# Delta by ScalarE's softplus in a Mamba block: one activation a block, and the first state's product block by block

**Profiler page.** One profiled execution on the slowest core, in us unless ns is written; L12 is line 12 of the kernel. 1 busy time (PEld: TensorE's weight loads), 2 busy tenths in 40 slices (PEclk: granted clock), 3 DMA queues, 4 the chain that ended last, 5 costly groups with the idle time before them and its releaser, 6 DMA issues. The chain is left out here.

```text
span 240.5 us, 3191 instructions; the slowest of 8 cores (236.0 to 240.5 us)
## 1 busy us (share of the span) xinstructions
PE 209.5 (87%) x1085; PEld 115.5 (48%) x1085; DVE 210.4 (88%) x344; ACT 184.2 (77%) x301; POOL 100.7 (42%) x58
## 2 busy tenths in 40 slices
PE   8999898189999799979988977799478999999994
PEld 2442244035445345435444543243234887877861
DVE  0799799997998979899999999968899999999922
ACT  2149999655998959997999899889987688977210
POOL 0200610655748584868786685662520110111100
PEclk9999769659999799999999999799959999999999
DMA  6783496204658759879899899962000000000002
GB/s 153 192 231 89 134 215 142 87 0 85 189 164 236 190 114 295 197 160 299 179 184 260 179 193 202 202 131 87 0 1 0 4 0 3 0 0 3 0 0 87
DMA packets 13119, 29.38 MB, mean 122 GB/s; under 512 B 4368, under 2 KB 4752, under 8 KB 13104
## 3 DMA queue, kind: packets, MB, share of 16 engines
q1 hardware_dynamic: 8160, 21.40, 31.2%
q0 software_dynamic: 2016, 7.60, 18.0%
q10 hardware_dynamic: 2928, 0.19, 0.9%
HBM read 22.60 MB, written 0.56 MB: 96 GB/s over the span
## 5 line engine op out<-in xcount | busy, mean ns | idle before, releaser
L873 PE MATMUL bank<-plane,table 128*128 128x512 fp8e4 (+1 forms) x432 | 101.4, 394 | 2.7 <-DVE plane L631 2.2
L326 POOL TENSOR_TENSOR h<-du,b_rows 128x2048 f32<-128x2048 f32 x15 | 68.1, 4538 | 47.3 <-DVE plane L631 30.0
L719 DVE TENSOR_TENSOR_SCAN h<-bank,h 128x512 f32<-128x512 f32 x64 | 73.9, 1206 | 7.8 <-ACT bank L413 7.8
L873 PEld LDWEIGHTS bank<-plane,table 128*128 128x128 f16 x432 | 43.5, 102 | 54.5 <-issue 10.8
L631 DVE TENSOR_SCALAR plane<-idx_s,side_mask 128x1024 uint16<-128x1024 uint16 (+1 forms) x108 | 46.5, 497 | 2.9 <-ACT idx_s L404 2.8
L413 ACT ACTIVATE bank<-delta,neg_a 128x512 f32<-128x512 f32 x64 | 41.9, 692 | 4.0 <-DVE h L719 4.0
L986 PE MATMUL bank<-xt_lo,w_gu 128*128 128x256 f16 (+1 forms) x176 | 38.6, 273 | 0.6 <-DVE xt_lo L836 0.6
L986 PE MATMUL bank<-xt_hi,w_gu 128*128 128x256 f16 (+1 forms) x176 | 38.6, 273 | 0.3
L943 PE MATMUL bank<-consts,h 128*128 128x128 f32 x128 | 21.9, 292 | 17.3 <-DVE h L719 17.0
L520 ACT ACTIVATE pair<-bit,lut_s,lut_d 128x512 f32<-128x512 int16 x42 | 30.7, 805 | 0.0
L392 ACT CAST w_gu<-bank 128x512 f16<-128x512 f32 (+1 forms) x44 | 24.6, 591 | 7.6 <-PE bank L873 7.6
(11 more groups left out here) (114 smaller groups left out, 205.5 us busy)
## 6 DMA issues: line engine op xcount, KB each, us to landing
idx_in<-in_idx_gu SPq DMA_DIRECT2D x20, 512.0 KB, 4.4
b_rows<-b_scratch SPq DMA_DIRECT2D x8, 512.0 KB, 5.5
acc_d<-y_part POOLq DMA_DIRECT2D x7, 512.0 KB, 6.9
z_t<-y_part POOLq DMA_DIRECT2D x6, 512.0 KB, 7.0
idx_in<-in_idx_dn SPq DMA_DIRECT2D x10, 256.0 KB, 6.1
xg_sb<-in_x_gate SPq DMA_DIRECT2D x1, 1024.0 KB, 5.6
idx_d<-in_idx_dn POOLq DMA_DIRECT2D x1, 768.0 KB, 9.1
idx_in<-in_idx_gu SPq DMA_DIRECT2D x2, 384.0 KB, 6.9
```

The lines of the kernel that those rows point to most:

```text
L326: pool.tensor_tensor(h[:, n % HSLOTS], du[:], b_rows[:, g % 2, n % GRP:n % GRP + 1, :].to_broadcast([P, ET, L]), ALU.mult).then_inc(S["db_ ...
L719: dve.tensor_tensor_scan(h[:, n % HSLOTS, et, :], decay_bank(n, et)[:], h[:, n % HSLOTS, et, :], 0.0, ALU.mult, ALU.add).then_inc(S["scan_ ...
L873: m = pe.matmul(bank[DEC_BANK[k % 3]][:, 0:w], table[:, b * PLANES + q, :], both[:, :, b], start=(q == 0 and b == 0), stop=(q == PLANES - ...
```

**Timings so far.**

| | before |
|---|---|
| median of three runs | 244.08 us |
| the profiled execution: its own time, its span | 242.64 us, 240.5 us |
| VectorE busy (DVE) | 210.4 us, 88% |
| TensorE busy (PE) | 209.5 us, 87% |
| ScalarE busy (ACT) | 184.2 us, 77% |
| GpSimd busy (POOL) | 100.7 us, 42% |

**Task.**

```python
delta = jax.nn.softplus(jnp.einsum('er,brl->bel', dt_proj_w, dt_lo) + dt_proj_b[None, :, None])
A = -jnp.exp(A_log)
def step(state, xs):
    d_t, B_t, C_t, u_t = xs
    dA = jnp.exp(d_t[..., None] * A)
    state = state * dA + (d_t * u_t)[..., None] * B_t[:, None, :]
    y_t = jnp.einsum('ben,bn->be', state, C_t)
    return (state, y_t)
...
y = y + D[None, :, None] * u
y = y * jax.nn.silu(z)
...
x = x + mamba(ctx_1024, layernorm(x))
x = x + ffn(layernorm(x))        # weights: lut[idx], gate and up 1376x512, down 512x1376
```

**Change tried.** Delta of a block was six steps: abs, relu, exp and ln on ScalarE, and on VectorE four operations, two of which form the rounding error of 1+exp. It becomes one softplus on ScalarE, read from the bank, with its own table set. The product of state 0 with B is taken a block at a time, each right after the `du` of its block. On ScalarE the cast of step 1 and the copy of `xdbl` come before the skip diagonals, the first decays come before the copies of step 0, and the fourth decay before the copies of step 1. `u_sb` and `d_diag` lie elsewhere, so that `h[:, 0]` overlaps neither, and the product of state 0 no longer waits for the skip matmuls. The count in `db_done` is one lower, as state 0 now counts in `db_block`.

```diff
--- before.py
+++ after.py
@@ -141,11 +141,11 @@
 
         with ExitStack() as before:
             xpad = sb("xpad", [P, ET, L + KC - 1], stack=before)
+            d_diag = sb("d_diag", [P, ET, P], stack=before)
+            u_sb = sb("u_sb", [P, ET, L], stack=before)
             conv_diag = sb("conv_diag", [P, 2, KC, P], stack=before)
             warm = sb("warm", [P, 512], F16, stack=before)
-            d_diag = sb("d_diag", [P, ET, P], stack=before)
-            u_sb = sb("u_sb", [P, ET, L], stack=before)
-            v_half = sb("v_half", [P, ET, L], stack=before)
+            sb("under_h", [P, ET, L], stack=before)
             v_tanh = sb("v_tanh", [P, ET, L], stack=before)
             xg_sb = sb("xg_sb", [P, ST, HID], stack=before)
             xproj_sb = sb("xproj_sb", [P, ET, NX], stack=before)
@@ -186,8 +186,7 @@
         names = """warm_ready cw_loaded cb_loaded vec_loaded consts_loaded lut_loaded xg_loaded proj_loaded
             x_loaded
             idxd_loaded half_ready halves_ready proj_half pad_zero setup_act diag_ready skip_diag lut_step table_ready xp_ready xpad_ready v_ready
-            vh_ready u_ready xdbl_ready xdbl_copied dt_ready abs_ready relu_ready exp_ready w_ready t_ready ln_ready
-            lnt_ready delta_ready du_ready ctt_ready ct_ready ud_ready ud_copied zstat zpow zn_ready ztanh_ready
+            vh_ready u_ready xdbl_ready xdbl_copied dt_ready delta_ready du_ready db_block ctt_ready ct_ready ud_ready ud_copied zstat zpow zn_ready ztanh_ready
             gz_ready gzt_ready gz_copied b_stored idx_cast planes_ready unit_ready unit_copied db_done dec_done scan_done
             ht_ready yp_ready y_even y_odd merged accd_done x1_ready fin_stat npow xn_ready xnt_ready xhi_ready
             xlo_ready
@@ -268,7 +267,7 @@
                     for s in range(SCAN_STEPS[(g - 2) * GRP], SCAN_STEPS[(g - 1) * GRP]):
                         if s + 2 < NS:
                             load_idx(s + 2)
-                    sp.wait_ge(S["db_done"], (g - 1) * GRP)
+                    sp.wait_ge(S["db_done"], (g - 1) * GRP - 1)
                 sp.dma_start(b_rows[:, g % 2], b_d[g * GRP:(g + 1) * GRP, :].partition_broadcast(P))\
                     .then_inc(b_loaded[g % 2], 16)
                 if g == 1:
@@ -316,7 +315,7 @@
             def state(n):
                 g = n // GRP
                 if n == 1:
-                    pool.wait_ge(S["db_done"], 1)
+                    pool.wait_ge(S["db_block"], ET)
                 else:
                     pool.wait_ge(S["planes_ready"], PLANES * SCAN_STEPS[n - 1])
                 if n % GRP == 0:
@@ -452,42 +451,37 @@
                     act.activation(neg_a[:], neg_a[:], ACT.Exp).then_inc(S["setup_act"], 1)
                     act.wait_ge(S["setup_act"], 1)
                     act.mul(neg_a[:], neg_a[:], -1.0).then_inc(S["setup_act"], 1)
-            act.preload_act_table_set("natural_log_exp_and_others")
+            cast(1)
+            act.preload_act_table_set("softplus")
+            act.wait_ge(S["xdbl_ready"], 1)
+            act.copy(xdbl[:], bank[6][0:NX, :]).then_inc(S["xdbl_copied"], 1)
             act.wait_ge(S["halves_ready"], 3)
             for et in range(ET):
                 act.mul(d_diag[:, et, :], ident, d_half[:, et:et + 1]).then_inc(S["skip_diag"], 1)
-            act.wait_ge(S["xdbl_ready"], 1)
-            act.copy(xdbl[:], bank[6][0:NX, :]).then_inc(S["xdbl_copied"], 1)
-            cast(1)
 
             for et in range(ET):
                 act.wait_ge(S["dt_ready"], et + 1)
                 act.wait_ge(S["u_ready"], U_ORDER.index(et) + 1)
-                act.activation(v_half[:, et, :], bank[CONV_BANK[et]][:], ACT.Abs, bias=vec[:, 1, et:et + 1])\
-                    .then_inc(S["abs_ready"], 1)
-                act.activation(delta[:, et, :], bank[CONV_BANK[et]][:], ACT.Relu, bias=vec[:, 1, et:et + 1])\
-                    .then_inc(S["relu_ready"], 1)
-                act.wait_ge(S["abs_ready"], et + 1)
-                act.activation(v_half[:, et, :], v_half[:, et, :], ACT.Exp, scale=-1.0).then_inc(S["exp_ready"], 1)
-                act.wait_ge(S["exp_ready"], et + 1)
-                act.activation(du[:, et, :], v_half[:, et, :], ACT.Ln, bias=1.0).then_inc(S["ln_ready"], 1)
+                act.activation(delta[:, et, :], bank[CONV_BANK[et]][:], ACT.Softplus, bias=vec[:, 1, et:et + 1])\
+                    .then_inc(S["delta_ready"], 1)
+            act.preload_act_table_set("exp_and_others")
             act.wait_ge(S["ctt_ready"], 1)
             act.copy(ct[:], bank[6][:, 0:TT * NX].rearrange("p (t k) -> p t k", k=NX)[:, :, DR + DS:NX])\
                 .then_inc(S["ct_ready"], 1)
-            copy_units(0)
-            cast(2)
             act.wait_ge(S["ct_ready"], 1)
             for r in range(DEC_RING):
                 decay(r)
+            copy_units(0)
+            cast(2)
             for tt in range(TT):
                 act.wait_ge(S["ud_ready"], tt + 1)
                 act.copy(acc_d[:, tt, :], bank[TURN_BANK[tt]][:]).then_inc(S["ud_copied"], 1)
+            decay(DEC_RING)
             copy_units(1)
             cast(3)
-            act.preload_act_table_set("exp_and_others")
 
             for n in range(DS):
-                for r in range(n * ET + DEC_RING, (n + 1) * ET):
+                for r in range(n * ET + DEC_RING, (n + 1) * ET if n else 0):
                     decay(r)
                 if n == 0:
                     act.wait_ge(S["zn_ready"], ST)
@@ -673,48 +667,25 @@
 
             planes(1)
 
-            def rounding(et):
-                dve.wait_ge(S["exp_ready"], et + 1)
-                dve.tensor_scalar(v_tanh[:, et, :], v_half[:, et, :], 1.0, None, ALU.add).then_inc(S["w_ready"], 1)
-                dve.wait_ge(S["w_ready"], et + 1)
-                dve.scalar_tensor_tensor(v_tanh[:, et, :], v_tanh[:, et, :], 1.0, v_half[:, et, :],
-                                         ALU.subtract, ALU.subtract).then_inc(S["t_ready"], 1)
-
-            def finish_delta(et):
-                dve.wait_ge(S["t_ready"], et + 1)
-                dve.wait_ge(S["relu_ready"], et + 1)
-                dve.tensor_tensor(delta[:, et, :], delta[:, et, :], v_tanh[:, et, :], ALU.subtract)\
-                    .then_inc(S["lnt_ready"], 1)
-                dve.wait_ge(S["ln_ready"], et + 1)
-                dve.wait_ge(S["lnt_ready"], et + 1)
-                dve.tensor_tensor(delta[:, et, :], delta[:, et, :], du[:, et, :], ALU.add)\
-                    .then_inc(S["delta_ready"], 1)
-
-            def delta_u(et):
+            dve.wait_ge(S["halves_ready"], 1)
+            for et in range(ET):
                 dve.wait_ge(S["delta_ready"], et + 1)
                 dve.scalar_tensor_tensor(du[:, et, OWN:], delta[:, et, OWN:], 0.5, u_sb[:, et, OWN:],
                                          ALU.mult, ALU.mult).then_inc(S["du_ready"], 1)
                 dve.scalar_tensor_tensor(du[:, et, 0:OWN], delta[:, et, 0:OWN], keep_half, u_sb[:, et, 0:OWN],
                                          ALU.mult, ALU.mult).then_inc(S["du_ready"], 1)
-
-            dve.wait_ge(S["halves_ready"], 1)
-            rounding(0)
-            for et in range(ET):
-                if et + 1 < ET:
-                    rounding(et + 1)
-                finish_delta(et)
-                if et:
-                    delta_u(et - 1)
-            delta_u(ET - 1)
-            dve.wait_ge(S["du_ready"], 2 * ET)
-            dve.wait_ge(S["ud_ready"], TT)
-            dve.wait_ge(b_loaded[0], 16)
-            dve.tensor_tensor(h[:, 0], du[:], b_rows[:, 0, 0:1, :].to_broadcast([P, ET, L]), ALU.mult)\
-                .then_inc(S["db_done"], 1)
+                if et == 0:
+                    dve.wait_ge(b_loaded[0], 16)
+                dve.wait_ge(S["du_ready"], 2 * et + 2)
+                dve.tensor_tensor(h[:, 0, et, :], du[:, et, :], b_rows[:, 0, 0, :], ALU.mult)\
+                    .then_inc(S["db_block"], 1)
 
             def scans(n):
-                dve.wait_ge(S["db_done"], n + 1)
+                if n:
+                    dve.wait_ge(S["db_done"], n)
                 for et in range(ET):
+                    if n == 0:
+                        dve.wait_ge(S["db_block"], et + 1)
                     dve.wait_ge(S["dec_done"], n * ET + et + 1)
                     dve.tensor_tensor_scan(h[:, n % HSLOTS, et, :], decay_bank(n, et)[:],
                                            h[:, n % HSLOTS, et, :], 0.0, ALU.mult, ALU.add).then_inc(S["scan_done"], 1)
@@ -730,7 +701,7 @@
             def lowest_bit(j):
                 if j == 0:
                     dve.wait_ge(S["idxd_loaded"], 16)
-                    dve.wait_ge(S["db_done"], DS)
+                    dve.wait_ge(S["db_done"], DS - 1)
                 if j >= 2:
                     dve.wait_ge(S["pairs_act"], (j - 1) * LINES)
                 dve.tensor_scalar(bit0[:, j % 2, :], idx_d[:, j, :], 1, None, ALU.bitwise_and)\
@@ -914,7 +885,7 @@
 
```

(2 more changed lines are left out.)

**Predicted.** VectorE was taken to set the pace from about 36 to 171 us. Scans 7.5 us earlier become 5.3 us at the gate, less a little in later waits: 239.2 us, between 236.3 and 242.0.

**Effect.** The kernel now needs 2.5% less time.

| | before | after |
|---|---|---|
| median | 244.12 us (four runs) | 238.02 us (four runs, 237.34 to 239.29) |
| ratio | 1 | 0.9748, 95% interval 0.9705 to 0.979 |
| span of the slowest core in the profile | 240.5 us | 236.1 us |
| VectorE / ScalarE busy | 210.4 / 184.2 us | 199.5 / 177.6 us |

The account below looks back on a forecast made before the run.

Parts of the forecast that it names:

- VectorE sets the pace up to 171 us, and a lead in the head is kept: From about 36 to 171 us VectorE sets the pace and the last matmuls follow at once, so earlier scans count.
- The softplus costs what the relu did: On ScalarE a softplus should cost about the relu's 0.68 us, so delta is complete near 30.8 us.
- The B rows become the limit of the first product, and the scans start near 37 us: B rows, issued at 26.53 us, land 4.9 us later near 31.4; scans start near 37, 7.5 us earlier.
- A part of the lead is lost in the gate's wait for the tanh of z: Gating multiply waits for ScalarE's tanh of z; starts about 43.6 instead of 48.97 us, a gain of 5.3 us.
- A little more is lost behind the gate: After the gate, later waits on decays and casts take 0.4 us off the 5.3 us gain.
- The way to the other side, decode steps on TensorE pacing everything from 52 us: From 52 us TensorE's decode steps, not the scans, set the pace; gain about 1 us, 243 us; within 1% given 0.13.

**Why the prediction was right, and which steps of it missed.**

The change brought 6.15 us of 244.1 (ratio 0.9748, 0.9705 to 0.979); 4.9 us had been forecast (239.2 us, range 236.3 to 242.0, measured 238.02). The 4.9 us lie just below the interval of the measured gain, 5.1 to 7.2 us. The main cause of the outcome: VectorE no longer does sixteen operations on 128x512 blocks (four for each of four blocks, 0.42 to 0.85 us each) between the dt products and the scans of state 0. With operations of the same kinds put back on scratch (VectorE busy 210.6 us, before 210.4), and all the rest of the change kept, the gain was gone (ratio 0.9998, 0.9954 to 1.0042).

- **VectorE sets the pace up to 171 us, and a lead in the head is kept.** That the lead is kept held. VectorE's row is not all nines, as the forecast read it: from 140 to 171 us it was busy for 26.5 of 31 us. Counted from the start of the dt products, the gate multiply came 5.5 us sooner, the gate and up matmuls 6.1 us sooner and the end 6.15 us. With the product of state 0 block by block and the decays first, but the old delta, the gate came 2.4 us later and the time rose by 1.3 us. With the tanh of z moved ahead on top of the change, the gate came 2.6 us sooner still and the time fell by 1.3 to 1.9 us more.
- **The softplus costs what the relu did.** It took 0.69 us against 0.68. The Trainium skill, "ScalarE: Activation LUTs", section "What ACT_TABLE_LOAD costs", gives an activation with a bias pointer about (N+335)/1.2 ns for every function; at N of 512 that is an estimate of 0.71 us. The trace agrees with it.
- **The B rows become the limit of the first product, and the scans start near 37 us.** The forecast was worked out on a core whose dt products start at 24.93 us: the product 6.5 us and the scans 12.1 us behind that. Measured as the median of the cores: 5.6 and 10.6 us. The limit was the one named (on the eight cores VectorE waited 2.1 to 3.9 us for the transfer), but its size missed: from the issue of the transfer to the product it took 3.9 to 5.5 us, median 4.1, where 4.9 had been taken from three transfers of the kernel before. The terms behind it took 5.0 us and had been put at 5.6.
- **A part of the lead is lost in the gate's wait for the tanh of z.** This held: the scans won 8.9 us and the gate 5.5, against 7.5 and 5.3 forecast. The forecast put the gate 18.7 us behind the start of the dt products, and it came at 18.57 as the median. VectorE waited 3.33 us there on cores 0 to 4 and 0.33 to 1.82 us on the other three. The premise, that TensorE ends decode step 1 hardly sooner, held for the median, 16.0 us behind the dt products in both kernels, but not for each core (14.4 to 17.7 after). With the tanh moved ahead, the wait was gone.
- **A little more is lost behind the gate.** This step missed. The forecast took 0.4 us off the 5.3 for later waits on decays and casts. No such loss is seen: from the gate to the gate-up matmuls the cores took 134.0 to 137.0 us before and 134.0 to 136.4 after, the median core 0.4 us less (134.76 and 134.36; the medians of gate and gate-up taken singly make it 0.6). The 0.4 us that were not lost and the 0.2 more at the gate are half of what lies between 4.9 and 6.15; the rest is within the interval of the measured gain.
- **The way to the other side, decode steps on TensorE pacing everything from 52 us,** did not come about: 243 us had been its time, 238.02 was measured, and a gate that came earlier still gained more.
- **What the forecast didn't price is ScalarE's own queue.** It counted only the copy, cast and tanh ahead of the gate. With three copies a block put back on ScalarE the gain fell from 6.15 to 4.0 us: then the table load and the first decay held the first scan (0.66 to 2.32 us on the eight cores), and the gate came 1.8 us later. So about two thirds of the gain stand on VectorE's shorter queue alone, and the last third needs both queues short; the intervals of 6.15 (5.1 to 7.2) and 4.0 (2.3 to 5.6) overlap, so the shares are rough. Of the parts of the change, the softplus with its order of loads gave 5.4 us by itself; the rest adds about 0.8, as it ends a wait of 5.4 to 6.5 us for the skip matmuls, whose operands lay where the product of state 0 is written; the wait for the tanh then takes back most of it. Those 0.8 us lie within the two intervals, so this size is not sharp.

**What to carry to other kernels.**

When an engine's queue in the head is shortened by a fused function, look for what the next joint operation waits for on other engines: here 8.9 us of earlier scans became 5.5 us at the gate, as a tanh whose input was ready at 31.67 us on one core, but which ran at 45.62, stood behind a copy that waited for TensorE. A small operation that gates a busy engine belongs ahead of such copies, and an operation that waits for the busy engine belongs behind them: with the old delta and the fourth decay, which waits for the first scan, ahead of such copies the kernel lost 1.3 us, though that move was not tested alone. To tell which engine's freed time is the gain, put the removed work back on scratch, one engine at a time, and see by the busy times that it is as much as was removed.

**What the runs showed of the hardware.**

A change of table set cost 1.28 us here and no more: the cast before the load ends at 24.48 us, the copy of `xdbl` starts at 25.79, 0.01 us after the load that began at 24.50 ends, and in the kernel with ScalarE's work put back the three rows around its load (35.05, 36.89, 38.18) are as tight. The Trainium skill, "ScalarE: Activation LUTs", section "What ACT_TABLE_LOAD costs", has the same 1283 ns for the load and about 1380 ns for a drain besides. The rows here show no such gap on either side of a load, and the measurement decides.

The gate's time has become dependent on TensorE's clock. In the kernel after, it started 16.93 to 20.26 us behind the dt products, where before all eight cores lay between 23.95 and 24.14. On each core it came 2.55 us behind the end of decode step 1. On core 1 TensorE was granted half its clock (1.2 of 2.4 GHz) from 28 to 36 us and ended decode step 1 at 44.14 us, 17.7 behind its dt products; on core 7 it was granted 0.58 and then the full clock, and ended the step at 39.29, 14.4 behind. The columns after the stretch are busy time of TensorE, its weight loads, VectorE, ScalarE and GpSimd, the granted clock, DMA share and GB/s; first core 1, then core 7, and core 7's TensorE rows:

```profile
28.00:32.00 4.00, 4.00 (x6) 1.33 (x4) 1.64 (x5) 1.65 (x3) 3.81 (x7) 0.50 0.66 211
32.00:36.00 4.00, 4.00 (x11) 1.39 (x11) 3.75 (x8) 3.23 (x5) 0.41 (x1) 0.50 0.99 243
```

```profile
28.00:32.00 4.00, 4.00 (x12) 1.44 (x11) 1.60 (x5) 3.77 (x6) 2.90 (x5) 0.58 0.94 342
32.00:36.00 4.00, 4.00 (x28) 2.84 (x26) 3.93 (x8) 3.21 (x7) 0.36 (x1) 1.00 0.91 140
```

```profile
24.91 3.69 PE L878 MATMUL bank<-xdbl,dt_sb 16*128 16x512 f32 x8 [1.05 <-ACT xdbl L457]
...
35.67 3.62 PE L844 MATMUL bank<-plane,table 128*128 128x512 fp8e4 x16
```

Before, decode step 1 ended as unevenly, 15.0 to 17.7 us behind the dt products, and VectorE's long queue hid it; now each such loss on TensorE reaches the gate through the copies on ScalarE. What made the clock fall at another moment on each core was not tested.
